# A fused four-layer kernel: four one-byte level buffers, and the last weight unit finished behind the up projection

**Profiler page.** How to read it: one execution, slowest core, us unless ns; L and a number is a source line. 1 busy time by engine, 2 the same in 40 slices (tenths; PEclk the granted TensorE clock), 3 DMA queues, 4 the chain that set the end, 5 groups by cost and what they waited for, 6 DMA issues and landing times.

```text
span 901.1 us, 10685 instructions
## 1 busy us (share of the span) xinstructions
PE 838.4 (93%) x3287; PEld 463.8 (51%) x3288; DVE 622.9 (69%) x980; ACT 420.1 (47%) x546; POOL 154.2 (17%) x174
## 2 busy tenths in 40 slices
PE   0599899887999999997999989999999999999998
PEld 0498799883444444442444434444454554543443
DVE  7788888787888888899989895063162552457535
ACT  5044377877777887777778840000011231243100
POOL 5200187000221221121102210000400121020000
PEclk9999999999999999999999989999999999999999
DMA  6795197500000000111010030005020000002022
GB/s 182 247 340 218 45 372 265 184 25 4 20 24 24 23 18 0 33 32 33 0 33 0 1 91 1 0 0 187 0 65 1 0 1 1 1 1 47 11 83 94
DMA packets 34875, 61.00 MB, mean 68 GB/s; under 512 B 6056, under 2 KB 8696, under 8 KB 34184
## 3 DMA queue, kind: packets, MB, share of 16 engines
q1 hardware_dynamic: 34040, 60.26, 19.6%
q0 software_dynamic: 704, 0.10, 0.3%
q10 hardware_dynamic: 80, 0.01, 0.0%
HBM read 50.84 MB, written 8.47 MB: 66 GB/s over the span
## 4 chain that ended last, share of the span: by engine, by line
PE 52%; DVE 26%; ACT 9%; issue 8%; POOL 2%; ACTq 1%; DMA 1%; SPq 0%; DVEq 0%; POOLq 0%
PE ps L952 50%; DVE acc L1573 8%; DVE T L1573 8%; ACT above L758 5%; DVE raw L1551 2%; DVE amax L1544 2%; DVE W2T L1573 1%; DMA raw<-in_w 1%; PE ps L1280 1%; DVE acc L1579 1%; ACTq L794 1%; DVE T L1579 1%; ACT X L833 1%; DVE W2T L1434 1%; ACT Yp L832 1%
## 5 line engine op out<-in xcount | busy, mean ns | idle before, releaser
L758 ACT ACTIVATE above<-raw,cst 128x1024 bf16<-128x1024 f32 (+2 forms) x225 | 272.5, 1233 | 92.5 <-DVE acc L1573 42.8
L1573 DVE SCALAR_TENSOR_TENSOR acc<-above,acc 128x1024 f32<-128x1024 bf16 (+2 forms) x112 | 151.0, 1348 | 33.3 <-ACT above L758 29.4
L952 PE MATMUL ps<-Up,W1T 128*128 128x512 f32 x344 | 159.6, 607 | 14.3 <-DVE Yp L1672 5.5
L952 PE MATMUL ps<-Up,W2T 128*128 128x512 f32 (+1 forms) x404 | 160.5, 593 | 0.0
L1573 DVE SCALAR_TENSOR_TENSOR T<-above,T 128x1024 f32<-128x1024 bf16 (+1 forms) x84 | 118.6, 1412 | 18.4 <-ACT above L758 15.1
L952 PE MATMUL ps<-Yp,W3T 128*128 (+3 forms) x618 | 109.1, 331 | 7.8 <-ACT Up L797 4.5
L952 PEld LDWEIGHTS ps<-Up,W1T 128*128 128x128 f32 x344 | 65.3, 194 | 96.6 <-issue 78.4
L952 PEld LDWEIGHTS ps<-Up,W2T 128*128 128x128 f32 (+1 forms) x404 | 66.5, 177 | 86.4 <-issue 86.2
L952 PEld LDWEIGHTS ps<-Yp,W3T 128*128 128x128 f32 (+1 forms) x618 | 81.9, 197 | 31.8 <-issue 30.1
L952 PE MATMUL ps<-X,W3T 128*128 128x512 f32 (+2 forms) x184 | 78.5, 578 | 0.0
L952 PE MATMUL ps<-X,W2T 128*128 128x512 f32 x140 | 61.3, 594 | 0.0
(11 more groups left out here) (344 smaller groups left out, 1005.2 us busy)
## 6 DMA issues: line engine op xcount, KB each, us to landing
W3T<-in_wa SPq DMA_DIRECT2D x8, 1024.0 KB, 6.3
raw<-in_w SPq DMA_DIRECT2D x20, 256.0 KB, 2.9
W3T<-kpad SPq DMA_DIRECT2D x9, 512.0 KB, 6.5
Up<-in_xconv SPq DMA_DIRECT2D x4, 1024.0 KB, 11.9
X<-in_xT SPq DMA_DIRECT2D x4, 1024.0 KB, 8.3
W1T<-in_wa SPq DMA_DIRECT2D x4, 1024.0 KB, 6.5
xkeep<-X SPq DMA_DIRECT2D x4, 1024.0 KB, 11.7
X<-xkeep SPq DMA_DIRECT2D x4, 1024.0 KB, 10.1
```

The lines of the kernel that those rows point to most:

```text
L758: nc.scalar.activation(above[0:h, m % 2, 0:w], raw[0:h, u % 2, 0:w], ACT.Relu, scale=STEEP, bias=cst[0:h, C_BND + i:C_BND + i + 1]).then_i ...
L952: return nc.tensor.matmul(o, l, r, start=start, stop=stop, **kw)
L1573: V.scalar_tensor_tensor(out=ac, in0=src, scalar=float(STEPS[i]), in1=ac, op0=ALU.min, op1=ALU.add).then_inc(s["m_used"], 1)
```

**Timings so far.**

| what | value |
|---|---|
| time, median of 3 runs | 903.86 us (902.32 to 905.05) |
| the profiled execution: its own time | 902.9 us |
| the profiled execution: span | 901.1 us |
| TensorE matmul busy | 838.4 us (93%) |
| VectorE busy | 622.9 us (69%) |
| ScalarE busy | 420.1 us (47%) |
| ScalarE's masks (L758) | 225 x, 272.5 us, 92.5 us idle before them |
| VectorE's level sums (L1573) | 112 x 1348 ns and 84 x 1412 ns for the two largest groups |

**Task.**

```python
def nf4_quant_dequant(w):                      # blocks of 64
    absmax = jnp.max(jnp.abs(flat), axis=1, keepdims=True)
    normalized = flat / jnp.where(absmax == 0, 1.0, absmax)
    bounds = (NF4_CODE[:-1] + NF4_CODE[1:]) * 0.5     # 15 bounds
    idx = jnp.searchsorted(bounds, normalized)
    return (NF4_CODE[idx] * absmax).reshape(shape)

gate = jnp.einsum('bsd,hd->bsh', x, dq1)       # w1, w2: 1376 x 512
up = jnp.einsum('bsd,hd->bsh', x, dq2)
h = silu(gate) * up
y1 = jnp.einsum('bsh,dh->bsd', h, dq3)         # w3: 512 x 1376
```

**Modification.** The two bf16 mask buffers become four of one byte per element, in the same space. The last unit's last three levels (`LATE`), its turn and its copy move behind the last up chunk; on TensorE the turn now stands between the products "1" and "2" of the first half. The chunk (1, NH-1) joins (TB-1, NH-1) as one whose silu and hidden product stand ahead of its levels. The levels are handed out anew: 8, 6 and 54 instead of 5, 7 and 56 to the convolution, the first feed-forward step and the adapters. VectorE makes T1 and T2 of the first half before S1 and S2, and the last unit is turned in banks 0 to 2 of PSUM.

```diff
-        above = sb("above", [P, 2, HALF], bf16)
+        NAB = 4
+        above = sb("above", [P, NAB, HALF], u8)
...
-        LAST_REST = UPS.index((TB - 1, NH - 1))
+        AHEAD = [UPS.index((1, NH - 1)), UPS.index((TB - 1, NH - 1))]
...
-        for name, k in ([("S1", 1), ("S2", 1), (("T1", 0), KH), (("T2", 0), KH), ("S4", 2), (("C11", 0, 0), 1), (("C11", 0, 1), 1),
+        for name, k in ([(("T1", 0), KH), (("T2", 0), KH), ("S1", 1), ("S2", 1), ("S4", 2), (("C11", 0, 0), 1), (("C11", 0, 1), 1),
...
-        NCV, NF0, NAD = 5, 7, 56
+        NCV, NF0, NAD, LATE = 8, 6, 54, 3
...
-        K_CONV = [min(max(g - 4, 0) // 2, NCV) for g in range(HG)]
+        K_CONV = [min(max(g - 3, 0) * 2 // 3, NCV) for g in range(HG)]
...
-                min(W12 - (-(PARTS - W12) * (n + 1 - UP_A) // UP_B), PARTS) for n in range(TB * NH)]
+                min(W12 - (-(PARTS - LATE - W12) * (n + 1 - UP_A) // UP_B), PARTS - LATE) for n in range(TB * NH)]
...
-        QBANK = [6 + i % 2 if i < QB[2] else 4 + i % 4 for i in range(QB[NU])]
+        QBANK = [6 + i % 2 if i < QB[2] else 4 + i % 4 if i < QB[NU - 1] else i - QB[NU - 1] for i in range(QB[NU])]
... ScalarE, a level
-                if m >= 2:
-                    act.wait_ge(s["m_used"], m - 1)
-                nc.scalar.activation(above[0:h, m % 2, 0:w], raw[0:h, u % 2, 0:w], ACT.Relu,
+                if m >= NAB:
+                    act.wait_ge(s["m_used"], m - NAB + 1)
+                nc.scalar.activation(above[0:h, m % NAB, 0:w], raw[0:h, u % 2, 0:w], ACT.Relu,
... ScalarE, the up projection
-                if n != LAST_REST:
+                if n not in AHEAD:
                     for k in parts_of(K_UP, n, AD_LAST):
                         level(k)
...
+            for k in range(PARTS - LATE, PARTS):
+                level(k)
+            evac_quant(NU - 1)
             product_done(act, TB * NH - 1)
... TensorE
-                    pe.wait_ge(s["d_mix"], MIX["T2", p])
+                    pe.wait_ge(s["d_mix"], MIX["T2", p] if p else MIX["S2"])
...
-            pe.wait_ge(s["a_qt"], QB[NU])
+            pe.wait_ge(s["a_qt"], QB[W3_FIRST + 2])
             for p in range(NP):
                 for kind, o in PRODUCTS:
+                    if (p, kind, o) == (0, "2", 0):
+                        pe.wait_ge(s["a_up"], plain_to(TB * NH - 1))
+                        turn_unit(NU - 1)
                     step(p, kind, o)
... VectorE
             for n in range(TB * NH):
-                if n == LAST_REST:
+                if n in AHEAD:
                     hidden(n)
                 for k in parts_of(K_UP, n, AD_LAST):
                     level(k)
-                if n not in PLAIN and n != LAST_REST:
+                if n not in PLAIN and n not in AHEAD:
                     hidden(n)
+            for k in range(PARTS - LATE, PARTS):
+                level(k)
...
             product_done(dve, TB * NH - 1)
+            dve.wait_ge(s["p_gu"], TB * NH)
+            sums1(0)
             dve.wait_ge(s["a_qt"], QB[NU])
-            dve.wait_ge(s["p_gu"], TB * NH)
             mix(S1, A21, A22, ALU.add)
             dve.wait_ge(s["d_mix"], MIX["S1"])
             mix(S2, S1, A11, ALU.subtract)
-            sums1(0)
+            dve.wait_ge(s["d_mix"], MIX["S2"])
```

More of the change, by code:

```diff
@@ L389, in build @@
         K_UP = [AD_LAST - (-(W12 - AD_LAST) * (n + 1) // UP_A) if n < UP_A else
-                min(W12 - (-(PARTS - W12) * (n + 1 - UP_A) // UP_B), PARTS) for n in range(TB * NH)]
-        assert K_UP[-1] == PARTS and K_AD[-1] == AD_LAST
+                min(W12 - (-(PARTS - LATE - W12) * (n + 1 - UP_A) // UP_B), PARTS - LATE) for n in range(TB * NH)]
+        assert K_UP[-1] == PARTS - LATE and K_AD[-1] == AD_LAST
         W3_FIRST = NH
@@ L418, in turns_up @@
         def turns_up(n):
-            late = units_between(K_AD[-2], PARTS)
+            late = units_between(K_AD[-2], PARTS - LATE)
             at = {u: next(i for i in range(TB * NH) if K_UP[i] >= LEV * (u + 1)) + (1 if u >= NU - 2 else 2) for u in late}
@@ L1567, in level @@
                 dve.wait_ge(s["m_ready"], m + 1)
-                src = above[0:h, m % 2, 0:w]
+                src = above[0:h, m % NAB, 0:w]
                 if i == 0:
```

**Effect.** Run time went down by 2.6%.

The changed kernel takes 880.1 us (879.68 to 880.3), where the kernel before took 904.0 us beside it: a ratio of 0.9737, 95% interval 0.972 to 0.9754. The forecast was 893 us, with a range of 886 to 900: the direction was right, and the gain of 23.9 us was more than twice the 11 us forecast.

What follows compares the result with a forecast made beforehand. The prediction took TensorE to bound the kernel (838.4 of 901.1 us are matmuls). Its terms, -5.6 (end of up projection) - 4 (chunk 30) - 2.5 (ScalarE's evictions) + 1 (convolution levels) = -11 us, gave 893.0 us, range 886 to 900.

Steps and rivals of the forecast that it cites:

- TensorE bounds the kernel: Whole kernel: 838.4 of 901.1 us are matmuls, so time comes only from TensorE's idle stretches and the low clock behind them.
- The end of the up projection: Last up chunk to down products: product "1" hides the last unit's end; 2.7 + 2.9 = 5.6 us gained.
- ScalarE's copies: Adapter products: TensorE's four waits on ScalarE's evictions, 8.0 us, come from two-buffer blocking; 2.5 us gained.
- Chunk 30: Up projection: four buffers let ScalarE catch up, gaining 4 us, half of the 9 us of wait and low clock.
- More levels in the convolution: Convolution: more levels may cost 1 us, with VectorE at about 2.2 us per group against TensorE's 2.45 us.
- The strongest way to the other side: Late levels delay S2, product "6" waits some 6 us, convolution evictions slip 5 us: about 908 us; chance of slower 0.04.

**Why the direction was right and the gain was more than twice the forecast.**

The main cause of the 23.9 us is that ScalarE no longer stands still with the next copy for TensorE behind a mask that waits for VectorE. With four mask buffers and nothing else of the change the kernel took 885.5 instead of 902.6 us, 17.1 us less, and with the whole change but only two buffers it took 898.0 us; with the end of the up projection alone it took 897.1 us, 5.4 us less. The rest of the change, new shares of levels and one chunk moved ahead of them, moved 1.5 us or less each way (904.0 us for the shares alone, 880.4 us for the changed kernel with the chunk put back).

- **TensorE bounds the kernel, so time comes from its waits and the low clock behind them: right.** All stages of the gain are waits or low clock of TensorE, and from product "6" on nothing changed (348.1 us in both).
- **The end of the up projection, forecast 5.6 us: right.** The forecast let product "1" hide the last unit's three levels and scaling, and found that S2 would be ready about 21 us after the last chunk, just as product "2" ends. Measured: 26.58 us from the last chunk to product "6" became 20.98 us, 5.6 us less, with VectorE's S2 done at 529.7 us and product "6" started at 530.06 us. The products "1" and "2" took 22.04 us at a clock that stood at 0.79 for the first 14 us, and now take 8.75 and 10.47 us at clock 1.00. That is 2.8 us of clock and 2.8 us of waits, as forecast (2.9 and 2.7). With that part alone the kernel was 5.4 us faster.
- **ScalarE's copies, forecast 2.5 us: this is the term that failed.** The cause was right, waits on copies of the adapter products that stand behind masks blocked by VectorE. But the forecast saw 8.0 us of them in four and took 2.5 us without a reason for leaving the rest, as if four buffers would take away only a third of a wait whose whole cause they remove. Measured with the buffers alone: the up projection starts 8.2 us earlier, all of the 8.0 us. The forecast also left out the same wait at the up projection's copies: 3.63 us before chunk 2, where 0.26 us are left, which is 3.4 us in the stage, another 1.7 us of low clock behind it (eight records took 5.40 us and now 3.70), and 1.6 us of small waits on copies up to 400 us. Together that is 8.2 + 3.4 + 1.7 + 1.6 = 14.9 us where 2.5 were booked.
- **Chunk 30, forecast 4 us: about 2.0 us.** The wait of 5.52 us became 3.47 us, and the low clock behind it stayed (0.91 from 400 to 440 us in both). The forecast took it for ScalarE's lag, and half of the 9 us of wait and clock without a row for the half. The lag is what the buffers remove. What is left is VectorE: from 205 to 409 us it waits for nothing that the profile shows, it is busy 189.8 of the 195 us up to 400 us, and it still owes levels when the hidden product of chunk 28 is due, whose end (409.04 us) lets chunk 30 start (409.10 us). With three buffers that product ends at 408.96 us, at nearly the same time. Taking chunk 28 ahead of its levels moved the wait to chunk 34, where it was 7.14 us, and the kernel took 884.1 us; with all four such chunks ahead it took 877.6 us, which is not clear of the noise against 880.1 us.
- **More levels in the convolution, forecast +1 us: about right for the shares alone (+1.4 us), nothing measurable in the changed kernel.** A wait of 1.17 us came in the first feed-forward step, and the adapters began 1.9 us later. In the changed kernel most of it came back because the clock stayed high behind the first adapter wait (4.48 us for 38 records, 6.00 us before), which the forecast did not foresee and no run explains. With the old shares the changed kernel took 879.7 us, which is the same.
- **Where the sum went wrong.** -5.6 - 4 - 2.5 + 1 = -11 us becomes, from the start of the adapters' second stretch on, -10.2 (adapters: 8.0 us of waits, 1.5 us of clock, 0.7 us not told apart), -3.4 (the first two chunks), -5.8 (up to chunk 30), 0.1 and -5.6 us; with the 1.9 us by which that stretch began later it is, before rounding, -22.9 us, the difference of the spans.

The strongest way to the other side was S2 coming too late, with product "6" waiting 6 us. It did not happen, not even with two buffers and the end alone moved: 21.0 us from the last chunk to product "6" there too.

What stays open is why the same wait of 2.37 us at the first adapter was followed by a low clock in some kernels (6.0 us or more for 38 records) and not in others (4.5 us); all that have the old shares of levels show it, of those with the new ones two of seven do. It is worth 1.5 us or more and was not tried by itself.

**What to carry to other kernels.**

When an engine does work for the bound engine and other work tied to a third engine in one program order, count every wait of the bound engine on it, in all stages, and ask of each whether the block is removed or only shortened: here four buffers instead of two won 17 us and three instead of two 19 us, while redistributing the same work won nothing. After that, look at who is now nearly full (VectorE at 97%) before moving single steps ahead of others, since its debt, and any time for which it then stands idle, comes back at the next step that needs it: one chunk moved ahead cost 4 us, and all four together gave a gain of 2.5 us that is not clear of the noise. Hide a small tail of one stage behind the part of the next stage that does not need it; the sum for that could be read from the rows of the trace before to 0.2 us.

**What the runs showed of the hardware.**

A one-byte destination and source made neither ScalarE's mask (1149 ns for 128x1024 from 205 to 400 us in both) nor VectorE's sum (1287 and 1286 ns) faster or slower.

VectorE's sums became longer when it hardly waited any more: 1430 instead of 1287 ns on average for 42 sums of 128x1024 from 205 to 400 us. All of this comes where a sum meets an instruction of GpSimd. Of the 77 sums of this size in that stretch after the change, the 46 that overlap no GpSimd instruction took 1224 to 1227 ns, as did the 16 that had begun when GpSimd's began. The 15 that began while GpSimd's ran took 2170 to 2261 ns. Together that is 14.4 us of VectorE's busy time in the very stretch in which it is nearly full; before the change 9 sums began behind GpSimd's, for 4.0 us. So part of the wait at chunk 30 may well be this overlap; no kernel without it was run. The lines after show the same for VectorE's first step of a unit, 0.69 us elsewhere:

```profile
188.09 0.69 DVE L1577 TENSOR_SCALAR acc<-above 128x1024 f32<-128x1024 uint8 x1
...
210.27 1.27 POOL L700 TENSOR_TENSOR Yp<-Yp 128x512 f32<-128x512 f32 x1 [49.80 <-ACT Yp L834]
...
215.18 1.23 DVE L1586 TENSOR_TENSOR acc<-acc,amax 128x1024 f32<-128x1024 f32 x1
215.38 2.15 POOL L700 TENSOR_TENSOR X<-X,Yp 128x512 f32<-128x512 f32 x1 [3.84 <-ACT X L834]
...
216.44 1.65 DVE L1577 TENSOR_SCALAR T<-above 128x1024 f32<-128x1024 uint8 x1
```

GpSimd's instruction at 215.38 us began while VectorE's of 215.18 us ran, and took 2.15 us where the one at 210.27 us, which came first, took 1.27 us. VectorE's at 216.44 us began before GpSimd's had ended (217.53 us), and took 1.65 instead of 0.69 us. VectorE's at 215.18 us came first and kept its 1.23 us. The Trainium skill, page "SBUF — State Buffer", section "SBUF: two separate sides", says that the two engines share a pair of ports as an exclusive lock, that whichever starts first has it for its whole instruction, and that the other is blocked meanwhile. By that rule only the one that comes second gets longer, by the rest of the other's time, and the trace agrees but for 0.15 us: GpSimd's instruction took 0.88 us more where 1.03 us were left, VectorE's 0.96 us more where 1.09 us were left, and the sums that came first took nothing more.
